# GpSimd prepares gather indices one window early, VectorE prepares a further chunk's, and ScalarE clears the message sums

## The edit

GpSimd copies the indices of the following window ahead of the last group of gathers of the current one, with two sets of registers in place of one; the first window's are copied before the steps begin. The index copy of a further chunk moves from GpSimd to VectorE, ahead of the work that VectorE does for that chunk. The clearing of `agg` moves from GpSimd (a memset once the last sum of layer 2 is done) to ScalarE (an activation after its last piece of layer 2). SyncE loads the message stage's first four index groups before the last step's stores and not among the first edge loads.

```diff
--- before.py
+++ after.py
@@ -554,6 +554,8 @@
                     sp.dma_start(dsts(own_dram, s), upk[:, 0:s.w]).then_inc(own_out, 16)
 
             run_steps(sp, steps_of)
+            for s in range(RING):
+                sp.dma_start(idx[:, s, :], src_c[:, s * K:(s + 1) * K]).then_inc(idx_in[s], 16)
             store(LAST)
 
             sp.wait_ge(summed_up, 3 * NBK)
@@ -564,8 +566,7 @@
                 if again:
                     sp.wait_ge(gathered[s], j * 16 * K)
                     sp.sem_inc(passed, 1)
-                sp.dma_start(idx[:, s, :], src_c[:, bass.ds(g * K, K)]).then_inc(idx_in[s], 16)
-                if again:
+                    sp.dma_start(idx[:, s, :], src_c[:, bass.ds(g * K, K)]).then_inc(idx_in[s], 16)
                     sp.wait_ge(m_done, g - 1)
                     sp.sem_inc(passed, 1)
                 sp.dma_start(eat[s], edge_t[:, bass.ds(g * GE, GE)]).then_inc(ea_in[s], 16)
@@ -593,17 +594,25 @@
             pool.wait_ge(in_row, 16)
             split_rows(pool, slice(1, len(ROWS)), rows_split)
 
-            near = Near(pool, "pool")
+            nears = [Near(pool, "pool0"), Near(pool, "pool1")]
+            more = nears[0]
             pool.wait_ge(spans, 2)
             pool.wait_ge(in_edges, 32)
 
-            def gather_window(s):
-
+            def fetch_indices(s):
+
+                near = nears[s.odd]
                 near.load(s)
                 pool.tensor_copy(idxg[:, s.odd, :], src_t[:, bass.ds(near.first(), GP)]).then_inc(idx_made, 1)
+
+            def gather_window(s, following):
+
+                near = nears[s.odd]
                 pool.wait_ge(idx_made, s.window + 1)
                 pool.sem_inc(passed, 1)
                 for j in range(GN):
+                    if j == GN - 1 and following:
+                        fetch_indices(following)
                     pool.wait_ge(near_used, s.group(j) + 1)
                     pool.sem_inc(passed, 1)
                     for i in chunks(j):
@@ -611,17 +620,16 @@
                             rows3[:, s.slot(i), :], None, parts_dram[s.layer % 2],
                             bass.IndirectOffsetOnAxis(ap=idxg[:, s.odd, i:i + 1], axis=0),
                         ).then_inc(s.rows_sem(j), 16)
-                with pool.Fori(near.first() + GP, near.end()) as c:
-                    n = near.count()
+                with pool.Fori(near.first() + GP, near.end()):
+                    n = more.count()
                     pool.wait_ge(more_used, n + 1)
-                    pool.tensor_copy(idxx[:, :], src_t[:, bass.ds(c, 1)]).then_inc(more_idx, 1)
                     pool.wait_ge(more_idx, n + 1)
                     pool.sem_inc(passed, 1)
                     pool.indirect_dma_start(
                         rowsx, None, parts_dram[s.layer % 2],
                         bass.IndirectOffsetOnAxis(ap=idxx[:, 0:1], axis=0),
                     ).then_inc(more_in, 16)
-                    near.used()
+                    more.used()
 
             def gathers_of(s):
                 if s.like == 2 * NBK:
@@ -632,17 +640,22 @@
                     pool.wait_ge(win_out, 16)
                     pool.dma_start(win[:, :, 0:2], win_dram.rearrange("(o g) c -> o g c", o=1)).then_inc(win_in, 16)
                 if s.near:
-                    gather_window(s)
+                    if s.like % NBK < NBK - 1:
+                        gather_window(s, s.then())
+                    elif s.layer < 2:
+                        gather_window(s, Step(s.g + 2, s.like + 2, False))
+                    else:
+                        gather_window(s, None)
                 else:
                     pool.wait_ge(parts_out[s.layer % 2], 48 * (NB, NBK, NB + NBK)[s.layer])
 
+            fetch_indices(Step(1, 1, False))
             run_steps(pool, gathers_of)
 
             pool.wait_ge(summed_up, 3 * NBK - 1)
             pool.wait_ge(rc_out, 16)
             pool.dma_start(cnt, rc_dram.rearrange("t p -> (t p)").partition_broadcast(P)).then_inc(cnt_in, 16)
-            pool.wait_ge(summed_up, 3 * NBK)
-            pool.memset(agg, 0.0).then_inc(cleared, 1)
+
             pool.wait_ge(averaged, LAST.ended(LEAD))
             pool.wait_ge(tab_out, 16 * (NBK + 1))
             with pool.Fori(0, SUPER) as j:
@@ -1171,7 +1184,7 @@
             spread(LAST)
             features(LAST)
             first_part(LAST)
-
+            nc.scalar.activation(agg, zeros[:, 0:1].broadcast_to([P, NPAD]), ACT.Copy).then_inc(cleared, 1)
 
             def relu_group(m, s):
                 act.wait_ge(m_sum, m + 3)
@@ -1465,6 +1478,7 @@
                 with dve.Fori(near.first() + GP, near.end()) as c:
                     n = near.count()
                     dve.wait_ge(more_used, n + 1)
+                    dve.tensor_copy(idxx[:, :], src_t[:, bass.ds(c, 1)]).then_inc(more_idx, 1)
                     dve.tensor_scalar(relx[:, 2:3], dst_f[:, bass.ds(c, 1)],
                                       con[:, bass.ds(s.tile + C_BASE, 1)], None, ALU.subtract).then_inc(more_rel, 1)
                     dve.wait_ge(more_rel, n + 1)
```

## The program it belongs to

```python
h = relu(layernorm(x))
for i in range(3):                                   # layers 0, 1, 2
    xp = relu(h @ lin_w[i].T + lin_b[i])
    agg = segment_sum(xp[src], dst, n) / max(count, 1)
    h = agg @ linl_w[i].T + linl_b[i] + h @ linr_w[i].T
    if i != 2:
        h = layernorm(relu(h)) * ln_g[i] + ln_b[i]
x = x + h
h = relu(layernorm(x))
m_in = concat([h[src], h[dst], edge_attr])           # message stage
messages = relu(m_in @ msg_w1 + msg_b1) @ msg_w2 + msg_b2
agg = segment_sum(messages, dst, n) / count          # 0 where count is 0
x = x + relu(concat([h, agg]) @ upd_w1 + upd_b1) @ upd_w2 + upd_b2
```

## Baseline

| what | value |
|---|---|
| time, median of 3 runs (range) | 2784.12 us (2783.02 to 2787.86) |
| time of the profiled execution, its span | 2783.33 us, 2781.5 us |
| TensorE matmul busy, share of the span | 2288.5 us, 82% |
| GpSimd busy | 1696.8 us, 61% |
| VectorE busy | 1437.2 us, 52% |
| ScalarE busy | 534.9 us, 19% |
| mean granted TensorE clock | 0.935 |
| layer 0, 240 to 800 us: TensorE, VectorE, GpSimd busy of 560.0 us | 490.8, 471.7, 254.8 us |
| layer 1, 860 to 1240 us: the same of 380.0 us | 349.0, 128.3, 272.0 us |
| layer 2, 1280 to 1655 us: the same of 375.0 us | 355.9, 133.2, 268.3 us |
| message stage, 1735 to 2780 us: the same of 1045.0 us | 836.1, 475.6, 775.8 us |

### Profiler output for the unedited kernel

The page is one execution under the profiler, slowest core; times in us unless marked ns, Lnnn a source line. Parts: engine busy times, 40 slices in busy tenths (PEclk is TensorE's granted clock), DMA queues, the critical chain, the costliest instruction groups (busy, mean ns, idle before and its releaser), DMA issues.

```text
span 2781.5 us, 71683 instructions
## 1 busy us (share of the span) xinstructions
PE 2288.5 (82%) x21578; PEld 1980.1 (71%) x21579; DVE 1437.2 (52%) x4965; ACT 534.9 (19%) x961; POOL 1696.8 (61%) x1810
## 2 busy tenths in 40 slices
PE   2488888888887899997999996887887777888786
PEld 2356666666676788886888885776777776877775
DVE  8588888888852333322333333444454444444443
ACT  1244444444420001100111111011111111101110
POOL 2024544544435777765777765777777777777774
PEclk8799999999999999998999997999989999899888
DMA  4334434434455776666776666555554554555453
GB/s 128 94 104 152 139 123 150 148 113 153 138 161 197 241 240 221 239 188 214 252 241 226 236 224 213 157 158 148 164 163 151 166 165 152 171 157 170 149 165 83
DMA packets 253824, 476.52 MB, mean 171 GB/s; under 512 B 126845, under 2 KB 191755, under 8 KB 247146
## 3 DMA queue, kind: packets, MB, share of 16 engines
q1 hardware_dynamic: 172506, 325.70, 34.1%
q0 software_dynamic: 68400, 142.83, 18.5%
q10 hardware_dynamic: 12768, 6.42, 0.8%
HBM read 384.85 MB, written 89.95 MB: 171 GB/s over the span
## 4 chain that ended last, share of the span: by engine, by line
PE 24%; issue 19%; POOL 19%; DVE 16%; DMA 14%; DVEq 6%; ACT 1%; POOLq 1%; SPq 1%; ACTq 0%
POOL rows_g L654 11%; PE ps_h L679 10%; POOL own L610 7%; DMA own<-parts_dram,idxg 6%; DMA rows_g<-table,idx 4%; DVE own L1416 3%; DVE own L1404 3%; DMA idx<-src_c 3%; PE ps_h L952 2%; PE ps_b L980 2%; PE ps_t L679 2%; PE ps_x L980 2%; DVEq L406 1%; DVE onehot L1460 1%; PE ps_x L679 1%
## 5 line engine op out<-in xcount | busy, mean ns | idle before, releaser
L610 POOL DMA_INDIRECT own<-parts_dram,idxg x816 | 791.2, 970 | 561.9 <-PE ps_h L679 302.3
L654 POOL DMA_INDIRECT rows_g<-table,idx x832 | 809.4, 973 | 265.9 <-issue 247.5
L679 PE MATMUL ps_h<-ring,tab 128*128 128x256 bf16 (+2 forms) x7497 | 923.2, 273 | 3.7 <-issue 1.5
L679 PEld LDWEIGHTS ps_h<-ring,tab 128*128 128x128 bf16 (+1 forms) x7497 | 716.6, 99 | 129.6 <-issue 14.0
L952 PE MATMUL ps_h<-onehot,tab 128*128 x2432 | 324.5, 295 | 72.2 <-issue 54.5
L952 PEld LDWEIGHTS ps_h<-onehot,tab 128*128 128x128 f32 x2432 | 305.9, 207 | 78.8 <-issue 77.6
L1179 ACT ACTIVATE tab<-rows_g 128x1024 f32<-128x1024 f32 x104 | 110.0, 1057 | 955.7 <-DVE rows_g L1665 939.5
L679 PE MATMUL ps_h<-onehot,own 128*128 128x128 bf16 x2448 | 191.8, 221 | 77.5 <-DMA own<-parts_dram,idxg 70.4
L1416 DVE TENSOR_SCALAR own<-iota,rows_g 128x392 bf16<-128x392 f16 x792 | 215.5, 327 | 58.0 <-issue 29.4
L679 PEld LDWEIGHTS ps_h<-onehot,own 128*128 128x128 bf16 x2448 | 162.3, 98 | 88.1 <-issue 45.0
L1640 DVE SCALAR_TENSOR_TENSOR onehot<-ps_t,con,dst_f 128x1024 f32 x152 | 194.2, 1278 | 9.5 <-issue 8.9
(11 more groups left out here) (199 smaller groups left out, 2397.8 us busy)
## 6 DMA issues: line engine op xcount, KB each, us to landing
ring<-adj_dram SPq DMA_DIRECT2D x32, 3136.0 KB
tab<-edge_t SPq DMA_DIRECT2D x104, 512.0 KB
tab<-dst_g SPq DMA_DIRECT2D x104, 512.0 KB
adj_dram<-ring SPq DMA_DIRECT2D x16, 3136.0 KB, 11.0
rows_g<-table,idx POOLq DMA_INDIRECT x832
own<-parts_dram,idxg POOLq DMA_INDIRECT x816
small<-xt_dram SPq DMA_DIRECT2D x48, 192.0 KB, 4.0
parts_dram<-tab SPq DMA_DIRECT2D x96, 96.0 KB
```

What stands on the lines that cost most here:

```text
L610: pool.indirect_dma_start(rows3[:, s.slot(i), :], None, parts_dram[s.layer % 2], bass.IndirectOffsetOnAxis(ap=idxg[:, s.odd, i:i + 1], axi ...
L654: pool.indirect_dma_start(rows_g[:, s, k, :], None, table, bass.IndirectOffsetOnAxis(ap=idx[:, s, k:k + 1], axis=0),).then_inc(gathered[s] ...
L679: return nc.tensor.matmul(at, lhs, rhs, start=start, stop=stop, skip_group_check=True)
```

## Forecast, written ahead of the run

The prediction took GpSimd to pace layers 1 and 2, and VectorE and TensorE in turn to limit layer 0. Its terms, -18 - 6 + 11 - 3, sum to -16 us: 2768 us expected, between 2742 and 2788.

## Measured

Run time went down by 0.6%.

The kernel after takes 2769.01 us (2766.56 to 2771.84), the kernel before 2785.99 us beside it: a ratio of 0.994, interval 0.9924 to 0.9955, about 17 us.

The account below looks back on a forecast made before the run.

Parts of the forecast that it names:

- GpSimd paces layer 1: Layer 1: GpSimd's gathers and two own copies set the pace; the change saves 1.3 us a window, about 18 us.
- Layer 2 saves 6 us, as VectorE comes late there: Layer 2: VectorE reaches the further copy after GpSimd's old copy, losing half or more of the saving; about 6 us remain.
- Layer 0 pays 11 us: Layer 0: further rows asked for later stall TensorE 0.5 us in 16 windows, 8 us; VectorE's own copies cost 3 us.
- the VectorE term: Layer 0: VectorE's own copy of the further chunk's indices costs 0.2 us each, 3 us.
- The start of the message stage gives 1 us: Message stage: it starts 1 us sooner, as its indices are loaded ahead.
- The layers' starts give 1 us each: Starts of layers 1 and 2: first gathers save about 1 us each, since their indices lie ready.
- The warned way to slower: Layer 0's further rows land 2 to 3 us late every window, layer 2 gains nothing: +40 - 18, about 2800 us.

## Looking back

### Why the prediction was right, and where its steps failed

**The main cause.** The kernel is 17 us faster (2769.01 against 2785.99 us) because GpSimd, which paced layer 1, needs less time per window. At the end of each window it used to make two index copies of its own, and the gather behind each waited 0.8 to 1.0 us for it. From the last gather of one window to the first of the next it took 4.22 us and now takes 2.51 us. The 15 windows of layer 1 fell from 371.9 to 350.8 us, 21.1 us. The two halves add up: with the early window copy alone layer 1 took 361.0 us (10.9 less), with VectorE's copy of the further chunk alone 362.4 us (9.5 less). Over the whole kernel the first half alone gained 21 us (2767.0 beside 2788.09 us), the second nothing (2787.95 beside 2788.09 us), as layer 0 gave back what layer 1 won.

**GpSimd paces layer 1: right.** The prediction had 1.3 us a window, 18 us for 15 windows; it was 1.4 us and 21.1 us. The term was small because it took 0.3 us off for the copy placed among the gathers; the copy takes 0.21 us, the next gather starts 0.16 us after it ends, and so the two gathers on either side of it are 1.32 us apart in place of 1.25. By GpSimd's rows alone the saving would be over 1.6 us; some of it goes where GpSimd stands about 1 us for VectorE ahead of the further gather, which it does in 5 of the 16 windows.

**Layer 2 saves 6 us, as VectorE comes late there: the size is small beside the scatter, the reason failed.** The 15 windows went from 374.9 to 371.9 us, and with code of layer 2 that did not change they took 372.0 us in another kernel. VectorE does come late: GpSimd stood idle for 21.5 us ahead of its further gathers in 300 us of the layer. But GpSimd had much of that time to spare. With the early window copy alone, where it waits for VectorE nowhere, the windows took 372.2 us, no less; that is one execution, and it was 8 us slower than its kernel's median. The step that failed took GpSimd's pace as the only limit of layer 2. The table before had TensorE busy for 355.9 of 375.0 us there, against 349.0 of 380.0 in layer 1: little over 1 us a window was to be had.

The runs showed this in its place. TensorE's own work needs about 23.8 us of the 24.8 us that a window takes after the change. With VectorE's copy moved to the start of the window, the windows took 24.29 us (364.4 us for 15), and GpSimd waited for free slots in its place (22.4 us against 10.8); the kernel took about 4 us less, with intervals that overlap. With half of the load of edge counts as well, TensorE's waits for gathered rows in 300 us went from 8.5 us to none, the windows to 23.80 us, and the kernel from 2762.62 to 2748.6 us; 7.4 us of that lie in the 15 windows and 5.1 us in the two steps ahead of them. So the time above TensorE's own work is in part how long gathers take to land beside that load; how much of the rest is VectorE's lateness and how much scatter is not settled.

The Trainium skill says in "DMA: Bandwidth & Descriptors", section "SWDGE vs HWDGE vs iDMA", that DMAs issued from GpSimd and from the other engines go into different queues inside each DMA engine and that the engine alternates between them. By that rule a gather shares each DMA engine with a large load that runs beside it, and waits less when the load is smaller. The run with half the load agrees, with waits for gathered rows of 8.5 us that went to none; that the engines alternate no trace here shows.

**Layer 0 pays 11 us: about the size, another place.** The prediction put 8 us on TensorE waiting for further rows that land late, 0.5 us in each of 16 windows, and 3 us on VectorE's added copies. TensorE waited for further rows only 4.4 us in all of layer 0, in 4 windows. Most of the loss is in one step, the last of the layer: 6.2 us (30.07 to 36.23 us), and 8 to 10 us in two other kernels with the same code in layer 0 (38.20 and 39.79 us). GpSimd now stands before the further gather until VectorE has come to the end of its window, and the next window's gathers stand behind it: they begin at 802.71 and not at 786.87. In the other steps, which last about 40 us, that does little harm; the last one has no matrices to make for the next, needs 30 us, and TensorE waits 3.9 us for its rows where it had no such wait. With VectorE's copy alone this step took 41.48 us; with layer 0 put back to GpSimd's copy it took 29.39 us, and the kernel 2763.0 us, 25 us under the kernel before in place of 17. The 15 steps ahead of it took 3.0 us more (607.9 to 610.9). This repeats: four kernels in which VectorE copies in layer 0 took 610.7 to 612.6 us, four in which GpSimd does 606.5 to 608.6. The size is that of the VectorE term, but whether VectorE's added copies or the 4.4 us of TensorE's waits make it was not separated.

**The start of the message stage gives 1 us: not seen.** The first gather came 15.2 us after the last sums were copied, against 18.0 us, so 2.8 us sooner in this pair of executions. With the old start of the stage the gap was 16.2 us in one of the other kernels, and with the new one 15.7 to 17.2, so most of the 2.8 us may be scatter. From the last sums to the end of the kernel it took 1108.3 us against 1108.6, and with only the clearing and the loads changed the kernel took 2788.25 us beside 2788.09.

**The layers' starts give 1 us each: not told from scatter.** The first two steps of layer 1 took 46.1 us against 46.8, those of layer 2 48.9 against 48.8.

**The warned way to slower** (further rows land 2 to 3 us late in every window of layer 0, and layer 2 gains nothing) came only in its second half, as layer 2 gained 3.0 us, within the scatter. In layer 0 GpSimd's further gather issues 0.95 us after VectorE's copy starts, and TensorE uses the rows 2.6 to 6 us after that issue in the first 15 windows and 10.4 us after it in the last; in 12 of the 16 it had no wait for them.

In sum the terms were -18, -6, +11, -3, and the trace has -21.1, -3.0, +9.2 (6.2 and 3.0) and -0.9 for the message stage and the layer starts together; the first step of layer 0, 2.7 us longer in this execution, is scatter (191.5 to 195.3 us over eight kernels). Together that is 13 us, the distance of the two profiled executions; the medians are 17 us apart. That the forecast of 16 us came so close is in part luck: layer 1's term was 3 us too small and layer 2's 3 us too large, and layer 0 paid in another place than the prediction said.

### What to carry to other kernels

An engine that issues gathers back to back is paced by everything between two gathers; a small copy costs little itself, but the wait of the next gather for it cost four times as much here (0.2 us and 0.8 us), and copying one window early hides that wait. Giving such a copy to another engine makes GpSimd stand until that engine comes (11.7 us ahead of layer 0's last window), and every gather behind it stands too: look at how far ahead it used to run, above all where a short step follows long ones. Before summing a saving over all stages, take the busy share of the next engine in each stage as the cap: layer 1 had 2 us a window to give, layer 2 little over 1.

### What the runs showed of the hardware that was not expected

- A gather of 128 rows is an instruction of 0.95 us on GpSimd, and one in layer 2, beside a load of 3.1 MB a step, landed 11.33 us after its issue. The Trainium skill says in "Perfetto Trace Analysis", section "DMA Instruction — SWDGE (GPSIMD)", that the end which the profiler gives for such an instruction is when its descriptors have been written, not when the data has moved. The trace agrees: the landing is seen only in who waits for it.
- A copy on GpSimd that nothing waits for costs the gathers almost nothing: 0.21 us for itself, and 0.16 us in place of 0.30 us of gap behind it.
